# A recommender's interaction tower: the contraction over the embedding place as three rounded products, with a block-diagonal factor built by ScalarE

**Trace summary.** One profiled execution on the slowest core, in us unless ns is written; L12 is line 12 of the kernel. 1 busy time (PEld: TensorE's weight loads), 2 busy tenths in 40 slices (PEclk: granted clock), 3 DMA queues, 4 the chain that ended last, 5 costly groups with the idle time before them and its releaser, 6 DMA issues.

```text
span 681.7 us, 11717 instructions
## 1 busy us (share of the span) xinstructions
PE 666.6 (98%) x3232; PEld 485.4 (71%) x3232; DVE 546.0 (80%) x1521; ACT 453.6 (67%) x1447; POOL 488.6 (72%) x427
## 2 busy tenths in 40 slices
PE   4999999999999999999999999999999999999998
PEld 1456767777877777777787777777787777777783
DVE  3688899889579898989769898989759998989910
ACT  1565868686377867687466867777557776768812
POOL 6799898878677878878667788868748554656710
PEclk9999999999999999999999999999999999999999
DMA  3423231303014120303012030302103020210000
GB/s 93 165 73 104 70 107 45 98 22 91 4 54 134 54 78 19 93 4 106 7 32 81 11 99 6 105 8 82 31 7 102 4 89 19 78 30 1 1 1 0
DMA packets 35975, 37.64 MB, mean 55 GB/s; under 512 B 17949, under 2 KB 21149, under 8 KB 35910
## 3 DMA queue, kind: packets, MB, share of 16 engines
q1 hardware_dynamic: 30790, 35.58, 16.5%
q0 software_dynamic: 5120, 1.32, 1.9%
HBM read 9.75 MB, written 0.00 MB: 14 GB/s over the span
## 4 chain that ended last, share of the span: by engine, by line
PE 88%; POOL 8%; issue 2%; DVE 0%; ACT 0%; DMA 0%; POOLq 0%; ACTq 0%; DVEq 0%
PE ps L869 61%; PE ps L831 13%; PE ps L846 5%; POOL emb_first L393 5%; PE ps L840 5%; POOL acc L428 2%; PE ps L939 1%; PE ps L973 1%; PE ps L800 1%; POOL emb L399 0%; PE ps L807 0%; PE ps L978 0%; DMA ids_first<-in_ids_first 0%; DVE x2t L694 0%; PE ps L815 0%
## 5 line engine op out<-in xcount | busy, mean ns | idle before, releaser
L428 POOL TENSOR_TENSOR acc<-acc,tmp_z 128x512 f32<-128x512 f32 x256 | 331.2, 1294 | 129.7 <-ACT tmp_z L543 120.3
L543 ACT ACTIVATE tmp_z<-ps,x0t 128x128 f32<-128x128 f32 x1024 | 292.7, 371 | 122.3 <-PE ps L869 121.0
L727 DVE SCALAR_TENSOR_TENSOR acc<-ps,x0t,acc 128x128 f32<-128x128 f32 x1152 | 322.9, 344 | 62.4 <-PE ps L869 60.4
L869 PE MATMUL ps<-k1h,x1h 128*128 128x512 f32 x640 | 306.0, 478 | 1.8 <-issue 1.1
L869 PE MATMUL ps<-k1l,x1h 128*128 128x512 f32 x640 | 253.3, 396 | 0.0
L869 PE MATMUL ps<-k1h,x1l 128*128 128x512 f32 x640 | 252.3, 394 | 0.0
L869 PEld LDWEIGHTS ps<-k1h,x1h 128*128 128x128 f32 x640 | 120.3, 188 | 56.6 <-DVE acc L727 23.7
L869 PEld LDWEIGHTS ps<-k1l,x1h 128*128 128x128 f32 x640 | 120.7, 189 | 40.5 <-issue 16.8
L869 PEld LDWEIGHTS ps<-k1h,x1l 128*128 128x128 f32 x640 | 120.3, 188 | 29.2
L399 POOL DMA_INDIRECT emb<-in_tables,rows_now x120 | 114.8, 956 | 20.2 <-POOL acc L428 7.1
L831 PE MATMUL ps<-p,k0w 120*128 120x512 f32 x224 | 114.0, 592 | 0.2 <-DVE p L665 0.2
(11 more groups left out here) (65 smaller groups left out, 187.6 us busy)
## 6 DMA issues: line engine op xcount, KB each, us to landing
v<-u SPq DMA_DIRECT2D x315, 80.0 KB
k1raw<-in_k SPq DMA_DIRECT2D x5, 512.0 KB, 5.7
k2w<-in_k SPq DMA_DIRECT2D x5, 512.0 KB
diag<-x0t SPq DMA_DIRECT2D x128, 10.0 KB
emb<-in_tables,rows_now POOLq DMA_INDIRECT x120
w<-in_W_top SPq DMA_DIRECT2D x1, 768.0 KB, 4.6
emb_first<-in_tables,rows_first POOLq DMA_INDIRECT x40, 3.0
consts<-in_consts SPq DMA_DIRECT2D x1, 564.0 KB, 4.8
```

The lines of the kernel that those rows point to most:

```text
L428: nc.gpsimd.tensor_tensor(acc[:, n % 2, ACC:, :], acc[:, n % 2, ACC:, :], tmp_z[:, (adds(k) - 1) % TMP_RING, :, :], ALU.add).then_inc(s_ad ...
L543: last_ = nc.scalar.activation(out[:, r, :], ps[:, k % BLK_BANKS, r * H:(r + 1) * H], ACT.Copy, scale=x0t[:, q % 2, n, m:m + 1])
L727: nc.vector.scalar_tensor_tensor(out=out, in0=src, scalar=factor, in1=out, op0=ALU.mult, op1=ALU.add).then_inc(s_y4, 1)
L869: mm = nc.tensor.matmul(ps[:, k % BLK_BANKS, :], x_[:, q % 2, cols], w_[:, R * b:R * (b + 1), :].rearrange("p m o -> p (m o)"), start=(i = ...
```

**Timings so far.**

| | before |
|---|---|
| time, median of 3 | 684.78 us (683.33 to 684.97) |
| the profiled execution: time, span | 685.16 us, 681.7 us |
| TensorE busy | 666.6 us (98%) |
| VectorE busy | 546.0 us (80%) |
| ScalarE busy | 453.6 us (67%) |
| GpSimd busy | 488.6 us (72%) |
| chain that ended last | TensorE 88%, GpSimd 8% |
| granted TensorE clock | 1.0 |

**Reference program.**

```python
e = jnp.stack([tbl_0[ids[:, 0]], ..., tbl_39[ids[:, 39]]], axis=1)    # (512, 40, 16)
x = x0 = e
for k in (k0, k1, k2):                      # (128, h, 40), h = 40, 128, 128
    x = jnp.einsum('bhd,bmd,ohm->bod', x, x0, k)
    outputs.append(jnp.sum(x, axis=-1))
z = jnp.concatenate(outputs, axis=1)        # (512, 384)
h = jnp.concatenate([z, dense_ctx], axis=1)
h = jnp.maximum(h @ W_top1 + b_top1, 0.0)
h = jnp.maximum(h @ W_top2 + b_top2, 0.0)
y = h @ W_top3
```

**Patch.** The contraction is three float32r matmuls of 328 columns into one bank: high part of x2t by high part of `diag`, high by low, low by high. It moves from slot 7 to slot 9 of a group. ScalarE rounds x2t to its high part at slot 4, VectorE subtracts for the low part at slot 5. The x0 factor is split likewise once a chunk (slots 14 and 16), and `diag`, twice as large, is filled by eight ScalarE activations a chunk at slots 20 to 34 (slots 2 to 9 of the first chunk, for itself), each of which scales the two parts of all four groups (320 elements in a partition) by one column of a 0/1 mask. The eight DMAs a chunk and the zeroing of `diag` are gone. Four buffers are laid over others to make room; where `tmp_z` now lies over the raw k1, ScalarE waits for the splitting of k1 in the first group.

```diff
-AT_G = 7
+AT_G = 9
+AT_X2H, AT_X2L = 4, 5
+AT_X0H, AT_X0L = 14, 16
+AT_DIAG = [20 + 2 * b for b in range(P // D)]
+AT_DIAG_0 = [2 + b for b in range(P // D)]
-AT_L3 = 29
+AT_L3 = 31
...
-        diag = sb("diag", [P, 2, NG, GB, M + 1])
+        x2h = sb("x2h", [P, 2, H], F32R)
+        x2l = sb("x2l", [P, 2, H], F32R)
+        x0hl = sb("x0hl", [P, 2, 2 * NG, M], F32R)
+        diag = sb("diag", [P, 2, 2 * NG, GB, M + 1], F32R)
...
-            def spread(slot, picked):
-                sp.wait_ge(s_took, picked)
-                for b in range(GB):
-                    rows = slice(b * D, (b + 1) * D)
-                    sp.dma_start(diag[rows, slot, :, b, 0:M], x0t[rows, slot, :, :]).then_inc(s_diag[slot], 16)
...
+            def high_x0(c):
+                nc.scalar.copy(x0hl[:, c % 2, 0:NG, :], x0t[:, c % 2, :, :]).then_inc(s_x0h, 1)
+
+            def diagonal(c, b):
+                act.wait_ge(s_x0l, c + 1)
+                nc.scalar.activation(diag[:, c % 2, :, b, 0:M], x0hl[:, c % 2, :, :], ACT.Copy,
+                                     scale=mask[:, b:b + 1]).then_inc(s_diag, 1)
+
+            def high_x2(g):
+                act.wait_ge(s_x2t, BASE + g + 1)
+                nc.scalar.copy(x2h[:, (g - 1) % 2, :], x2t[:, (g - 1) % 2, :]).then_inc(s_x2h, 1)
...
+                            if t == 0 and k < BLOCKS:
+                                act.wait_ge(s_k1l, 4 + (adds(k) - 1) // 2)
...
+            def low_x0(c):
+                dve.wait_ge(s_x0h, c + 1)
+                nc.vector.tensor_tensor(x0hl[:, c % 2, NG:, :], x0t[:, c % 2, :, :], x0hl[:, c % 2, 0:NG, :].bitcast(F32),
+                                        ALU.subtract).then_inc(s_x0l, 1)
+
+            def low_x2(g, contracted):
+                slot = (g - 1) % 2
+                dve.wait_ge(s_misc, contracted)
+                dve.wait_ge(s_x2h, g)
+                nc.vector.tensor_tensor(x2l[:, slot, :], x2t[:, slot, :], x2h[:, slot, :].bitcast(F32),
+                                        ALU.subtract).then_inc(s_x2l, 1)
...
-            def contract(t, g, x2t_value, value):
+            def contract(t, g, value):
...
-                pe.wait_ge(s_x2t, x2t_value)
-                pe.wait_ge(s_diag[q % 2], spread_count(t, q))
+                pe.wait_ge(s_x2l, t * TG + g)
+                pe.wait_ge(s_diag, (q + 1) * GB)
                 bank_free(value)
-                nc.tensor.matmul(ps[:, MISC, 0:GB * (M + 1)], x2t[:, (g - 1) % 2, :],
-                                 diag[:, q % 2, n, :, :].rearrange("p b m -> p (b m)"),
-                                 start=True, stop=True).then_inc(s_misc, 1)
+                for i, (x_, part) in enumerate(((x2h, 0), (x2h, NG), (x2l, 0))):
+                    mm = nc.tensor.matmul(ps[:, MISC, 0:GB * (M + 1)], x_[:, slot, :],
+                                          diag[:, q % 2, part + n, :, :].rearrange("p b m -> p (b m)"),
+                                          start=(i == 0), stop=(i == 2))
+                mm.then_inc(s_misc, 1)
```

More of the change, by code:

```diff
@@ L188, in build @@
         acc = sb("acc", [P, 2, ACC + R, H])
-        tmp_z = sb("tmp_z", [P, TMP_RING, R, H])
         x2t = sb("x2t", [P, 2, H])
-        diag = sb("diag", [P, 2, NG, GB, M + 1])
+        x2h = sb("x2h", [P, 2, H], F32R)
+        x2l = sb("x2l", [P, 2, H], F32R)
+        x0hl = sb("x0hl", [P, 2, 2 * NG, M], F32R)
+        diag = sb("diag", [P, 2, 2 * NG, GB, M + 1], F32R)
         mask = sb("mask", [P, GB])
@@ L198, in build @@
         k0w = sb("k0w", [KP, K1B, H])
-        k0_turned = sb("k0_turned", [KP, K1B * H])
         copies = sb("copies", [XK, COPIES], BF16)
@@ L203, in build @@
         ident_b = sb("ident_b", [P, P], BF16)
-        consts = sb("consts", [P, COPIES + M + P])
         z1 = sb("z1", [P, B])
@@ L211, in build @@
         w2 = sb("w2", [P, N1 // P, N2])
+        consts = w1[:, :, :].rearrange("p k n -> p (k n)")[:, 0:COPIES + M + P]
+        k0_turned = w2[0:KP, :, :].rearrange("p k n -> p (k n)")[:, 0:K1B * H]
         w3 = sb("w3", [P, N2 // P])
@@ L216, in build @@
         top = k1raw[:, :, :].rearrange("p m o -> p (m o)")
+        tmp_z = top[:, (N1 + N2) // P * B:].rearrange("p (i r h) -> p i r h", i=TMP_RING, r=R)
         h1 = top[:, 0:N1 // P * B].rearrange("p (i b) -> p i b", b=B)
         h2 = top[:, N1 // P * B:(N1 + N2) // P * B].rearrange("p (i b) -> p i b", b=B)
-        y = sb("y", [1, B])
+        y = u1[0:1, :]
         ps = ctx.enter_context(nc.psum_tensor("ps", [P, 8, CH], F32))
@@ L280, in build @@
         s_x2t = sem("s_x2t")
-        s_diag = [sem(f"s_diag{i}") for i in range(2)]
+        s_x2h = sem("s_x2h")
+        s_x2l = sem("s_x2l")
+        s_x0h = sem("s_x0h")
+        s_x0l = sem("s_x0l")
+        s_diag = sem("s_diag")
         s_l3 = sem("s_l3")
@@ L287, in misc_count @@
             return BASE + MISC0 + MISC_ORDER.index((t, q, what, i)) + 1 if t >= 0 else BASE
-        def spread_count(t, q):
-            return t * (CHUNKS // 2 * GB * 16) + (BASE + (q // 2 + 1) * GB * 16)
         def lot(j):
@@ L314, in _ @@
                 sp.sem_inc(s_v[at % V_RING], S_IN * 16)
-            for i in range(2):
-                sp.sem_inc(s_diag[i], BASE)
             load(consts[:, :], "consts", s_const)
@@ L339, in shift @@
                         sp.dma_start(v[j * M:(j + 1) * M, slot, :], u1[s:s + M, :]).then_inc(s_v[slot], 16)
-            def spread(slot, picked):
-                sp.wait_ge(s_took, picked)
-                for b in range(GB):
-                    rows = slice(b * D, (b + 1) * D)
-                    sp.dma_start(diag[rows, slot, :, b, 0:M], x0t[rows, slot, :, :]).then_inc(s_diag[slot], 16)
             def load_top():
+                sp.wait_ge(s_sel, 1)
+                sp.wait_ge(s_k0w, 1)
                 sp.dma_start(w1[:, :, :], t_["W_top1"][0:3 * P, :].rearrange("(k p) n -> p k n", p=P)
@@ L367, in tile @@
                         shift(t * CHUNKS + (q + 1), (q + 1) % CHUNKS, misc_count(t, q, "U1", 0))
-                        spread((q + 1) % 2, misc_count(t, q, "PICK", 0))
                     if t == 0 and q < 3:
@@ L376, in tile @@
                         load_ids(HT * t + q // 2 + 1)
-            sp.wait_ge(s_zero, 4)
-            spread(0, BASE + 2)
             all_tiles(tile)
@@ L507, in took_u1, with took_pick @@
                 nc.scalar.copy(u1[:, :], ps[0:KP, bank, :]).then_inc(s_took, 1)
-            def took_pick(slot, spread_value, value):
-                act.wait_ge(s_diag[slot], spread_value)
+            def took_pick(slot, value):
                 act.wait_ge(s_misc, value)
@@ L557, in tile @@
                         nc.scalar.copy(z2[:, slice(t * P, (t + 1) * P)], gsb[:, M, 0:P]).then_inc(s_z2, 1)
+                    if b == AT_X2H and t * TG + g > 0:
+                        high_x2(t * TG + g)
+                    if not (last and q == CHUNKS - 1):
+                        if s == AT_X0H:
+                            act.wait_ge(s_took, misc_count(t, q, "PICK", 0))
+                            high_x0(c + 1)
+                        if s in AT_DIAG:
+                            diagonal(c + 1, AT_DIAG.index(s))
+                    if k in AT_DIAG_0 and t == 0:
+                        diagonal(0, AT_DIAG_0.index(k))
                     if s == AT_X1 and not (last and q == CHUNKS - 1):
@@ L566, in tile @@
                         if what == "PICK":
-                            took_pick((q + 1) % 2, spread_count(t, q - 1), value)
+                            took_pick((q + 1) % 2, value)
                         if what == "T":
@@ L586, in _ @@
             round_k1(1)
-            took_pick(0, BASE, BASE + 2)
+            took_pick(0, BASE + 2)
+            act.wait_ge(s_took, BASE + 2)
+            high_x0(0)
             round_k1(2)
@@ L599, in _ @@
             end = misc_count(TILES - 1, CHUNKS - 1, "G", NG - 1)
+            high_x2(TILES * TG)
             act.wait_ge(s_misc, end + 1)
@@ L625, in _ @@
             nc.vector.memset(parts[:, :, :, :], 0.0).then_inc(s_pads, 1)
-            for buf in (diag[:, :, :, :, 0:M].rearrange("p s n b m -> p (s n b) m"), gsb[:, :, 0:LAG]):
+            for buf in (gsb[:, :, 0:LAG],):
                 nc.vector.memset(buf, 0.0).then_inc(s_zero, 1)
@@ L629, in _ @@
             for i in range(2):
-                nc.vector.tensor_copy(diag[:, i, :, :, M], mask[:, :].unsqueeze(1).to_broadcast([P, NG, GB])
+                nc.vector.tensor_copy(diag[:, i, 0:NG, :, M], mask[:, :].unsqueeze(1).to_broadcast([P, NG, GB])
                                       ).then_inc(s_zero, 1)
-            dve.wait_ge(s_zero, 4)
+                nc.vector.tensor_scalar(diag[:, i, NG:, :, M], mask[:, :].unsqueeze(1).to_broadcast([P, NG, GB]),
+                                        0.0, None, ALU.mult).then_inc(s_zero, 1)
+            dve.wait_ge(s_zero, 5)
             dve.wait_ge(s_k0, 32)
@@ L730, in tile @@
                         final(t, g, contracted(g - 3))
```

(30 more changed lines are left out.)

**Forecast.** TensorE's matmuls were taken to bound the kernel: 684.8 us, less 5.7 for cheaper contractions, plus 0.8 of new stalls and 0.6 at the end, gives 680.5 us, range 676.5 to 686.0.

**After the run.** New time over old: 1.0544, so slower.

The changed kernel takes 721.48 us (720.33 to 721.88, 4 runs) beside 684.34 us for the kernel before: a ratio of 1.0544, with a 95% interval of 1.053 to 1.0557. It is 37.1 us slower, where 4 us faster was forecast.

The account below looks back on a forecast made before the run.

Parts of the forecast that it names:

- Three rounded matmuls take 0.45 to 0.47 us for 0.55, which saves 5.7 us over 64 contractions.: On TensorE, three rounded 328-column matmuls replace each float32 contraction, saving 0.08 to 0.10 us each, 5.1 to 6.4 in all.
- the fixed part that was allowed for: In each rounded TensorE matmul, a possible fixed 0.02 us beside the column time, making one of 328 columns 0.157 us.
- TensorE is the bound, and all other engines have free time.: Where the change acts, the chain of waits runs almost only through TensorE's matmuls; all other engines have free time.
- Both engines still fit: ScalarE goes from 52.9 to 63.3 us in 80, VectorE from 63.5 to 66.1.: Over two chunks, 80 us, the added work on ScalarE and VectorE still fits, though VectorE is already full in 310 to 315.
- VectorE gets about 1.3 us more a chunk.: VectorE's added work per chunk, about 1.3 us, sized by its 0.48 us for 320 elements.
- I allow 0.8 us of new stalls: New stalls cost 0.8 us in all; four banks hide most of ScalarE's lag from scalings in slots 20 to 35.
- the 0.6 us allowed at the end: At the kernel's end the last contraction waits for two roundings, adding 0.6 us.
- The strongest rival named: Scalings make ScalarE free banks late; TensorE stalls 0.5 us more in each of 16 chunks: 688.5 us, no chance of its own.

**Why the prediction was wrong.**

The forecast was 680.5 us (676.5 to 686.0), slightly faster; the kernel took 721.5.

**The main cause.** The time was lost by where work stands in the order of each engine, not by its amount. Two things cost it. The figures by slot are sums over the 16 chunks of the intervals between the starts of successive blocks on TensorE. First, the contraction moved from slot 7 to slot 9 of a group. At slot 39 it comes one block before the next chunk's first matmul, which waits, as it always did, for all of ScalarE's earlier copies: 17.0 us over the chunks. With this wait loosened by one copy, and all else of the change kept, the kernel took 709.5 us, 12.0 less. The contraction also no longer fills the time in which TensorE waits for a bank at slots 7 and 8: 7.8 us (the two intervals sum to 30.2 us, and 32 blocks of 0.70 need 22.4; in the kernel before they sum to 31.1 with 8.3 us of contractions in them). Moved alone in the kernel before, the contraction cost 22.0 us (706.1 against 684.1). Second, VectorE's subtraction for the low part of x2t stands at slot 5 ahead of the product that layer 1 needs at slot 9, and in 12 of the chunks with such a product it took 1.34 to 1.68 us for 0.28, since GpSimd's add of 1.29 us ran at the same time: 14.3 us, by the interval behind slot 9, which is 2.08 us with a short subtraction and 3.12 to 3.47 with a long one. With three quarters of each add left out the longest subtraction took 0.52 us and the kernel 703.7, 17.8 less; 12.2 of these are in the interval behind slot 9.

The account by intervals: +17.0 (slot 0), +7.8 (bare bank wait), +14.3 (stretched subtraction), -6.3 (shorter contractions, 0.10 us in the 63 ahead of the last block), and 4.3 that these terms leave over: 37.1 us, the difference of the sums of all intervals, 654.47 and 617.32. Head and tail of the kernel add 0.9 to the span.

**Three rounded matmuls take 0.45 to 0.47 us for 0.55, which saves 5.7 us over 64 contractions.** The duration is right, at the low end: the chain shows 0.45 us. The estimate by columns from the 512-column matmuls (0.233 us) held without the fixed part that was allowed for. But the time of a contraction did not count everywhere. The 15 at slot 7 stood in a wait: the interval behind slot 7 sums to 17.0 us in the kernel before, with a contraction in it, and to 17.0 after, without one.

**TensorE is the bound, and all other engines have free time.** This reading of the chain was the step that failed in kind. VectorE had no part in the chain of the kernel before, yet TensorE kept to its pace: in every chunk the block of slot 8 started 0.05 us after VectorE had emptied its bank, and the contraction at slot 7 covered the wait. A chain names what was last, not by how much. The layer-1 product was nearly as tight: it ended 0.37 to 0.46 us before its matmul started, against 0.15 us where the matmul waits for it, so there was room for 0.3 us at most, and not for 1.4.

**Both engines still fit: ScalarE goes from 52.9 to 63.3 us in 80, VectorE from 63.5 to 66.1.** A scaling took longer than thought (0.60 us, not 0.48), but its records overlap their neighbours, and ScalarE's busy time rose by 63.3 us in the whole kernel, 4.0 a chunk, where 5.2 were expected. In the same 80 us, of a kernel that had become slower, ScalarE was busy 57.5 us and VectorE 63.1. The amount did not matter: with the wait loosened, the subtraction a slot later and the scalings halved (0.59 to 0.31 us) the kernel took 700.6 us, for 702.1 with full scalings. But the average over 80 us can't say whether an instruction fits between two others. VectorE was full in 310 to 315 us, which the prediction quoted and passed by; that is where the subtraction went. The Trainium skill has this case in "Perfetto Trace Analysis", section "Optimizing Scalar/DVE Operations": ScalarE and VectorE may cause bubbles on other engines without being saturated. This trace agrees: VectorE is 81% busy and holds 25% of the chain.

**VectorE gets about 1.3 us more a chunk.** Mis-sized: four subtractions at a mean of 0.55 us and one of 0.40 are 2.6 us, twice that. Most of the excess falls at one slot: the subtraction at slot 5 of a chunk's first group took 1.34 to 1.68 us in 13 of the 15 chunks that have one, those of the other groups 0.27 to 0.30 in all but two cases.

**"I allow 0.8 us of new stalls."** This is the term of the sum that failed: it measured 43.5 us (37.1, and the 6.4 saved that it swallowed), for 1.4 with the 0.6 us allowed at the end. The move from slot 7 to 9 was in the diff and entered no term of the sum. The strongest rival named, ScalarE freeing its banks late by 0.5 us a chunk, had the right kind (a stall at each chunk) but the wrong reason and size: TensorE does wait for ScalarE at slot 0, for the copy of a contraction that now comes late, and it did so too in the kernel before with the contraction moved and no scaling in it.

**The move could not just be left out.** With the contraction of the changed kernel back at slot 7 it took 732.1 us (at a granted clock of 0.988), and TensorE's matmuls waited 31.3 us in 15 times for VectorE's subtraction: the chain from x2t over ScalarE's rounding and the subtraction is too long for slot 7. So the extra steps between sum and contraction made the move needed. With the wait at slot 0 loosened and the subtraction at slot 6 the kernel took 702.1 us, still 18.0 above the one before. Slots 7 to 10 took 16.9 us more than their own work there, 11.2 of it waits for a bank at slots 7 and 8. With the subtraction given to GpSimd, and the wait loosened, it took 707.6: the contraction then waited for GpSimd.

**Open.** In the other groups of a chunk an add also overlaps the subtraction at times, but begins 0.13 us after it or is about to end, and leaves it at 0.28 us; what sets this timing was not tried. Nor was a kernel whose rounding and subtraction cost nothing, so the 18.0 us left after both mendings are told by where they stand and not by a run that takes them away. About 5 of the 17.0 us at slot 0 do not come with the move alone, and their cause is open.

**What to carry to other kernels.**

When a step on the bottleneck engine is made of more, shorter ones that need prepared operands, price the preparation as a chain, and look at which slot it ends in; then ask what the step covered where it stood and what its new neighbour waits for. A counting wait ("all copies so far are done") that cost almost nothing with three blocks in between cost about 1 us a chunk with one. An average load says that work fits somewhere, not that it fits at the slot where it is put.

**What the runs showed of the hardware.**

A VectorE subtraction of two SBUF tiles of 128x128 took 0.27 to 0.30 us when alone, and in 15 of 64 cases it lasted until about 0.15 us after the end of a GpSimd add of two SBUF tiles. The timelines of both engines around one case, 326 to 332 us in the changed kernel (start us, duration us, engine, line): first VectorE,

```profile
327.18 0.68 DVE L726 TENSOR_REDUCE z<-ps 128x32 f32<-128x512 f32 x1
327.78 1.67 DVE L717 TENSOR_TENSOR x2l<-x2t,x2h 128x128 fp32r<-128x128 f32 x1
329.37 0.68 DVE L693 TENSOR_TENSOR p<-ps,v 120x512 f32<-120x512 f32 x1
```

then GpSimd:

```profile
327.02 0.96 POOL L396 DMA_INDIRECT emb<-in_tables,rows_now  x1
328.00 2.69 POOL L425 TENSOR_TENSOR acc<-acc,k1raw 128x512 f32<-128x512 f32 x2
```

The first of the two adds runs from 328.00 to 329.29, and the subtraction ends at 329.45. That is so in five chunks: the add begins 0.21 to 0.23 us after the recorded start of the subtraction. In eight others the add began 0.08 to 0.10 us before the subtraction, which then took 1.34 to 1.36 us. An add that began 0.13 us after the subtraction left it at 0.28, in 12 cases. With adds of 0.46 us for 1.29 the longest subtraction was 0.52 us. Gathers on GpSimd at the same time (0.96 us) left it at 0.28. VectorE's sum of the partial results (one SBUF operand) took 1.52 us beside an add and 1.49 without one, and its evictions, with one operand in PSUM, 0.34 us either way. The Trainium skill has this rule in "SBUF — State Buffer", sections "Who interferes with whom" and "SBUF: two separate sides": a VectorE operation with both inputs in SBUF contends with a GpSimd operation that reads SBUF, and whichever starts first holds the pair of ports for its whole instruction. The eight and the 12 cases agree with it, and so do the 0.52 us. The five cases of 1.67 us do not show who came first: by the recorded starts it was the subtraction, and one of 0.28 us met an add at the same distance of 0.23.

The float32r matmuls took the time of their columns: 0.45 us for three of 328 (0.150 each) and 0.233 us for one of 512, while one plain float32 product of 328 columns took 0.55.
